# Attention scores of a conditioned transformer block: three bf16 parts on 97 to 100 rows, or two fp32r parts on two row tiles of 64

## The edit

q and k are split into two fp32r parts, and three products are kept (high by high, high by low, low by high). With the mask row and the three maxima rows that is 52 rows, so two heads fit on the 128 rows: one at row 0, one at row 64, each a row tile of 64. The uses go head by head (two query tiles of one head in one bank), and a pair of transposed scores is one head on each row tile. The rows of ones are set by fills of the whole stacks on VectorE and GpSimd instead of by transfers; the middle parts and GpSimd's low parts go; the rows of maxima are stored with two transfers per unit. The path for other masks is changed alike.

```diff
-ROWS = 100
-ONE_ROW, MAX_ROW = 96, 97
+ROWS = 52
+ONE_ROW, MAX_ROW = 48, 49
+ROW_TILE = 64
+PAIRS = H // 2
-Q_PARTS = (0, 1, 2, 0, 1, 0)
-K_PARTS = (0, 0, 0, 1, 1, 2)
+Q_PARTS = (0, 0, 1)
+K_PARTS = (0, 1, 0)
...
-                return nc.tensor.matmul(bank, at_head(qst[0:MAX_ROW, :, P * tile:P * (tile + 1)], 16 * b + 4 * g + i),
-                                        at_head(kst[0:MAX_ROW, :, b, :], 4 * g + i), start=True, stop=True)
+                at = ROW_TILE * (i % 2)
+                return nc.tensor.matmul(bank, of_head(qst, at, MAX_ROW, PAIRS * b + 2 * g + i // 2, slice(P * tile, P * (tile + 1))),
+                                        of_head(kst[:, :, b, :], at, MAX_ROW, 2 * g + i // 2, slice(0, KB)),
+                                        start=True, stop=True, tile_position=(at, 0))
...
-                for i in range(2 * pr, 2 * pr + 2):
-                    last = nc.tensor.matmul(PS[:, 2 * slot_ + i % 2, :],
-                                            at_head(kst[0:ROWS, :, b, P * kt:P * (kt + 1)], 4 * g + i),
-                                            at_head(qst[0:ROWS, :, BLK * half:BLK * (half + 1)], 16 * b + 4 * g + i),
-                                            start=True, stop=True)
+                for i in range(2):
+                    at = ROW_TILE * i
+                    last = nc.tensor.matmul(PS[:, 2 * slot_ + i, :],
+                                            of_head(kst[:, :, b, :], at, ROWS, 2 * g + pr, slice(P * kt, P * (kt + 1))),
+                                            of_head(qst, at, ROWS, PAIRS * b + 2 * g + pr, slice(BLK * half, BLK * (half + 1))),
+                                            start=True, stop=True, tile_position=(at, 0))
...
-                    for i in range(2):
-                        last = scores(PS[:, 4 + n % 3, KB * i:KB * (i + 1)], u // 4, u % 4, 2 * pr + i, qt)
+                    for j in range(2):
+                        last = scores(PS[:, 4 + n % 3, KB * j:KB * (j + 1)], u // 4, u % 4, 2 * pr + h, 2 * qq + j)
...
-                nc.tensor.matmul(PS[:, 7, P:BLK].rearrange("p (r t) -> p r t", r=3), identb[:, :],
-                                 identb[:, None, :].to_broadcast([P, 3, P]), start=True, stop=True)
+                nc.tensor.matmul(PS[:, 7, P:BLK].rearrange("p (r t) -> p r t", r=3), identb[0:ROW_TILE, :],
+                                 identb[0:ROW_TILE, None, :].to_broadcast([ROW_TILE, 3, P]), start=True, stop=True,
+                                 tile_position=(0, 0))
...
-                nc.vector.tensor_tensor(rest[:, n % 2, :], PS[:, bank_of[it], :], parts[:, 0, :],
-                                        ALU.subtract).then_inc(rest_done, 1)
-                if n < ITEMS_FIRST:
-                    dve.wait_ge(rest_done, n + 1)
-                    nc.vector.tensor_copy(parts[:, 1, :], rest[:, n % 2, :]).then_inc(mid_done, 1)
+                nc.vector.tensor_tensor(parts[:, 1, :], PS[:, bank_of[it], :], parts[:, 0, :],
+                                        ALU.subtract).then_inc(lo_done, 1)
...
-                sp.dma_start(qst[MAX_ROW:ROWS, 4 * u:4 * u + 4, :], nmT[:, u % 2, :]).then_inc(m_dma, 16)
+                for h in range(2):
+                    sp.dma_start(qst[ROW_TILE * h + MAX_ROW:ROW_TILE * h + ROWS, 2 * u:2 * u + 2, :],
+                                 nmT[48 * h:48 * (h + 1), u % 2, :].bitcast(F32)).then_inc(m_dma, 16)
...
+            nc.gpsimd.memset(kst[:, :, :, :], 1.0).then_inc(k_ones, 1)
+            for n in range(1, 4):
+                nc.gpsimd.memset(qst[:, 4 * n:4 * (n + 1), :], 1.0).then_inc(k_ones, 1)
...
+            nc.vector.memset(qst[:, 0:4, :], 1.0).then_inc(q_ones, 1)
...
-            def middle_parts(n):
-                n = SPLITS.index(ITEMS[n])
-                act.wait_ge(rest_done, n + 1)
-                nc.scalar.copy(parts_of(SPLITS[n])[:, 1, :], rest[:, n % 2, :]).then_inc(mid_done, 1)
```

More of the change, by code:

```diff
@@ L137, in cond_block @@
             r_qst = sb1("r_qst", [P, UNITS * 4 * S // 2], F32)
[L138 to L146, removed]
+            qst = view(r_qst, 0, [NB * PAIRS, S])
+            r_split = sb1("r_split", [P, 6144], F32)
+            ksp = view(r_split, 0, [KC, 2, NB * KB], F32R)
+            qsp = view(r_split, 2048, [2, 2, S], F32R)
+            numer = view(r_split, 4096, [S])
+            recips = view(r_split, 5120, [S])
+            kst = sb1("kst", [P, PAIRS, NB, KB], F32)
             vaug = sb1("vaug", [P, UNITS, KT, 4, 2 * D], F32)
@@ L200, in cond_block @@
         dve_step = sem("dve_step")
-        g_x, g_proj, g_hi, g_mid, g_lo, g_kdma = (sem(n) for n in ("g_x", "g_proj", "g_hi", "g_mid", "g_lo", "g_kdma"))
+        g_x, g_proj, g_hi, g_lo, g_kdma = (sem(n) for n in ("g_x", "g_proj", "g_hi", "g_lo", "g_kdma"))
         g_mx, g_red, g_min = (sem(n) for n in ("g_mx", "g_red", "g_min"))
@@ L253, in cond_block @@
             for s_ in range(2 * QT):
-                USES.append(("scores", u, s_ // 2, s_ % 2))
+                USES.append(("scores", u, s_ // 4, s_ // 2 % 2, s_ % 2))
                 if u and s_ == SPLIT_LAG - 1:
@@ L324, in project @@
                 for b in range(NB):
-                    sp.dma_start(kst[ONE_ROW:ONE_ROW + 1, :, b, :],
-                                 mbias[0:1, b:b + 1, bass.ds(kb * KB, KB)].to_broadcast([1, H, KB])).then_inc(g_kdma, 16)
+                    for at in (0, ROW_TILE):
+                        sp.dma_start(kst[at + ONE_ROW:at + ONE_ROW + 1, :, b, :],
+                                     mbias[0:1, b:b + 1, bass.ds(kb * KB, KB)].bitcast(F32).to_broadcast([1, PAIRS, KB])).then_inc(g_kdma, 16)
                 sp_wait(g_kdma, G_KDMA * (k + 1))
@@ L370, in general_pe @@
             pe.wait_ge(q_half, N_Q)
-            pe.wait_ge(rows_dma, 112)
+            pe.wait_ge(rows_dma, 64)
+            pe.wait_ge(v_evac, NB * KT)
             for v in range(4):
@@ L380, in general_pe @@
                 for b in range(NB):
-                    with pe.Fori(0, 4) as g:
+                    for g in range(4):
                         n = 2 * QT * UNITS * kb + 2 * QT * 4 * b + 2 * QT * g
                         pe.wait_ge(g_kdma, G_KDMA * kb + G_KDMA)
[L384 to L387, removed]
-                                for i in range(2):
-                                    last = scores(PS[:, 4 + pr, KB * i:KB * (i + 1)], b, g, 2 * pr + i, qt)
-                                last.then_inc(g_mx, 1)
+                        for m in range(2 * QT):
+                            qq, pr, h = m // 4, m // 2 % 2, m % 2
+                            if m >= 2:
+                                pe.wait_ge(g_red, n + m - 1)
+                            for j in range(2):
+                                last = scores(PS[:, 4 + h, KB * j:KB * (j + 1)], b, g, 2 * pr + h, 2 * qq + j)
+                            last.then_inc(g_mx, 1)
                         pe.wait_ge(g_red, n + 2 * QT)
@@ L503, in _, with stack_q @@
             sp.wait_ge(consts, 2)
+            sp.wait_ge(k_ones, 1)
             for b in range(NB):
-                sp.dma_start(kst[ONE_ROW:ONE_ROW + 1, :, b, :],
-                             mbias[0:1, b:b + 1, S - KB:S].to_broadcast([1, H, KB])).then_inc(rows_dma, 16)
-            def stack_q(b, c, products):
+                for at in (0, ROW_TILE):
+                    sp.dma_start(kst[at + ONE_ROW:at + ONE_ROW + 1, :, b, :],
+                                 mbias[0:1, b:b + 1, S - KB:S].bitcast(F32).to_broadcast([1, PAIRS, KB])).then_inc(rows_dma, 16)
+            def stack_q(b, c):
                 sp.wait_ge(lo_done, SPLITS.index(("q", b, c, 1)) + 1)
-                for n in products:
-                    sp.dma_start(qst[n:ONE_ROW:PRODUCTS, H * b + HC * c:H * b + HC * (c + 1), :],
-                                 qsp[:, (2 * b + c) % 3, Q_PARTS[n], :]).then_inc(q_dma[2 * b + c], 16)
+                sp.wait_ge(k_ones, 2 * b + c + 1)
+                pairs = slice(PAIRS * b + 4 * c, PAIRS * b + 4 * (c + 1))
+                for n in range(PRODUCTS):
+                    for at in (0, ROW_TILE):
+                        sp.dma_start(qst[at + n:at + ONE_ROW:PRODUCTS, pairs, :],
+                                     qsp[at:at + ROW_TILE, c, Q_PARTS[n], :].bitcast(F32)).then_inc(q_dma[2 * b + c], 16)
             def stack_q_half(half, signal):
-                at = slice(BLK * half, BLK * (half + 1))
-                for part, ready in enumerate((hi_done, mid_done, lo_done)):
+                cols = slice(BLK * half, BLK * (half + 1))
+                if half == 0:
+                    sp.wait_ge(q_ones, 1)
+                for part, ready in enumerate((hi_done, lo_done)):
                     sp.wait_ge(ready, SPLITS.index(("q", 0, 0, half)) + 1)
@@ L519, in stack_q_half @@
                         if Q_PARTS[n] == part:
[L520 to L524, removed]
+                            for at in (0, ROW_TILE):
```

(68 more changed lines are left out.)

105 lines of the change are left out of this document (52 added, 53 removed).

## The program it belongs to

```python
ada = silu(c @ ada1_w + ada1_b) @ ada2_w + ada2_b
shift_msa, scale_msa, gate_msa, shift_mlp, scale_mlp, gate_mlp = split(ada, 6, axis=1)
scores = einsum('bhnd,bhmd->bhnm', q, k) * scale
scores = where(mask, scores, -inf)
attn_out = einsum('bhnm,bhmd->bhnd', softmax(scores), v) ... @ proj_w + proj_b
x = x + gate_msa * modulate(layernorm(attn_out), shift_msa, scale_msa)
mlp_out = gelu(x @ fc1_w + fc1_b) @ fc2_w + fc2_b
x = x + gate_mlp * modulate(layernorm(mlp_out), shift_mlp, scale_mlp)
```

## Baseline

| | us |
|---|---|
| median of 3 runs | 249.87 (249.47 to 250.37) |
| profiled execution, its own time | 250.09 |
| its span in the trace | 248.3 |
| TensorE busy | 235.3 (95%) |
| VectorE busy | 185.3 (75%) |
| ScalarE busy | 133.7 (54%) |
| GpSimd busy | 70.7 (28%) |
| VectorE busy from 30 to 40 us (in front of the loop) | 8.77 |
| TensorE busy from 30 to 40 us | 9.31 |
| mean granted clock | 0.981 |

### Its profile

How to read it: one execution, slowest core, us unless ns; L and a number is a source line. 1 busy time by engine, 2 the same in 40 slices (tenths; PEclk the granted TensorE clock), 3 DMA queues, 4 the chain that set the end, 5 groups by cost and what they waited for, 6 DMA issues and landing times.

```text
span 248.3 us, 3737 instructions
## 1 busy us (share of the span) xinstructions
PE 235.3 (95%) x1318; PEld 146.3 (59%) x1318; DVE 185.3 (75%) x411; ACT 133.7 (54%) x186; POOL 70.7 (28%) x86
## 2 busy tenths in 40 slices
PE   6999997999999999999999999999999999999970
PEld 2447553344434343444435388888888888888870
DVE  3185998789878989889183259616869789799994
ACT  2143235377857789999764898105920393159100
POOL 0163143101030105664864002490101702131020
PEclk9999999799999999999999999999999999999995
DMA  6997987847692965770353054050000200020021
GB/s 177 299 231 190 247 159 172 255 124 220 225 300 88 289 186 243 155 202 5 107 138 110 1 157 110 0 169 3 0 0 4 84 0 0 3 84 0 30 102 48
DMA packets 20293, 30.53 MB, mean 123 GB/s; under 512 B 4117, under 2 KB 14253, under 8 KB 20142
## 3 DMA queue, kind: packets, MB, share of 16 engines
q1 hardware_dynamic: 19980, 30.17, 42.5%
q10 hardware_dynamic: 290, 0.07, 0.2%
HBM read 15.61 MB, written 6.43 MB: 89 GB/s over the span
## 4 chain that ended last, share of the span: by engine, by line
PE 81%; DVE 10%; DMA 3%; issue 3%; ACT 2%; POOL 0%; SPq 0%; ACTq 0%; POOLq 0%
PE PS L909 11%; PE PS L927 11%; PE PS L1084 11%; PE PS L916 10%; PE PS L1056 6%; PE PS L1058 6%; PE PS L1057 6%; PE PS L981 6%; PE PS L1087 5%; DVE nmax L1347 5%; PE PS L872 4%; DMA r_x<-in_xT 2%; ACT r_x L1190 2%; PE PS L859 1%; PE PS L876 1%
## 5 line engine op out<-in xcount | busy, mean ns | idle before, releaser
L1347 DVE TENSOR_REDUCE nmax<-PS 128x2 f32<-128x512 f32 x128 | 80.8, 685 | 12.3 <-PE PS L909 12.0
L1190 ACT ACTIVATE r_x<-PS 128x1024 f32<-128x1024 f32 x64 | 62.6, 1025 | 23.2 <-PE PS L916 22.5
L909 PE MATMUL PS<-kst,r_qst 97*128 97x256 bf16 x256 | 45.8, 277 | 1.5 <-DVE nmax L1347 1.5
L909 PEld LDWEIGHTS PS<-kst,r_qst 97*128 97x128 bf16 x256 | 21.2, 98 | 43.8 <-DVE nmax L1347 30.7
L1084 PE MATMUL PS<-w_parts,hidden_high 128*128 128x512 f32 x112 | 40.3, 400 | 0.0
L916 PE MATMUL PS<-r_qst,kst 100*128 100x512 bf16 x128 | 38.0, 384 | 0.8 <-DMA r_qst<-nmT 0.7
L1223 ACT ACTIVATE hidden<-PS,b1s 128x512 f32<-128x512 f32 x32 | 22.1, 689 | 28.5 <-PE PS L1058 26.1
L927 PE MATMUL PS<-r_x,vaug 128*32 128x512 f32 x256 | 34.5, 612 | 0.4 <-ACT r_x L1190 0.4
L754 POOL TENSOR_TENSOR nwt<-nwt,halves 128x4 f32<-128x4 f32 (+2 forms) x10 | 10.4, 1041 | 73.8 <-DVE nwt L1398 73.8
L1459 DVE TENSOR_TENSOR hidden_low<-hidden,hidden_high 128x512 fp32r<-128x512 f32 x32 | 23.3, 732 | 7.0 <-ACT hidden_high L1224 6.6
L1087 PE MATMUL PS<-w_parts,hidden_low 128*128 128x256 f32 x98 | 27.5, 281 | 0.0
(11 more groups left out here) (92 smaller groups left out, 321.3 us busy)
## 6 DMA issues: line engine op xcount, KB each, us to landing
r_qst<-r_split SPq DMA_DIRECT2D x18, 256.0 KB, 4.8
attention_rows<-r_ots SPq DMA_DIRECT2D x8, 512.0 KB, 2.9
r_x<-in_xT SPq DMA_DIRECT2D x4, 512.0 KB, 7.8
x_block<-in_x SPq DMA_DIRECT2D x4, 512.0 KB, 7.0
r_split<-attention_rows SPq DMA_DIRECT2D x4, 512.0 KB, 5.2
r_split<-reciprocals SPq DMA_DIRECT2D x4, 512.0 KB, 4.6
r_qst<-r_split SPq DMA_DIRECT2D x12, 128.0 KB, 3.2
kst<-r_split SPq DMA_DIRECT2D x12, 128.0 KB, 3.9
```

The source lines that it names most:

```text
L909: return nc.tensor.matmul(bank, at_head(qst[0:MAX_ROW, :, P * tile:P * (tile + 1)], 16 * b + 4 * g + i), at_head(kst[0:MAX_ROW, :, b, :], ...
L1190: nc.scalar.activation(probs[:, k % 4, :, :], PS[:, 2 * slot_:2 * slot_ + 2, :], ACT.Exp, scale=float(D) ** -0.5).then_inc(signal, 1)
L1347: nc.vector.tensor_reduce(nmax[:, u % 2, 2 * pr:2 * pr + 2, qt], PS[:, 4 + n % 3, :].rearrange("p (i t) -> p i t", i=2), AX.X, ALU.max, ne ...
```

## On the chip

New time over old: 1.0157, so slower.

| | before | after |
|---|---|---|
| median of 4 runs, us | 250.05 (249.47 to 250.37) | 253.95 (253.49 to 254.26) |
| profiled execution, its own time | 250.09 | 254.26 |
| its span in the trace | 248.3 | 252.4 |
| mean granted clock | 0.981 | 0.965 |

The ratio is 1.0157, with a 95% interval of 1.0132 to 1.0183: the change makes the kernel 3.9 us slower.

What follows compares the result with a forecast made beforehand. TensorE was taken to pace the loop of exponentials, with VectorE close behind and ScalarE the limit where it also casts weights. The sum was 249.9 - 4.5 (loop) + 0.5 (maxima transfers) = 245.9 us, range 241.0 to 251.5.

Steps and rivals of the forecast that it cites:

- The gain in the loop: Loop of exponentials: net 0.2 us less per period, in about 22 of some 27 periods, giving 4.5 us.
- more than 0.3 us a period can't come, because VectorE's maxima then fill the period: Loop of exponentials: VectorE, busy 9.69 of 11 us, caps the gain at 0.3 us a period.
- the two terms on TensorE: Loop, per period: overlapped pairs of transposed scores save 0.2 us; maxima lose 0.09 us and win perhaps 0.1 us back.
- other-side case: Row halves do not overlap, or the 1.2 GHz clock returns in the loop: about 253 us; slower had chance 0.23.
- The front: In front of the loop VectorE paces, 8.77 of 10 us, and keeps all its reductions; no change in time counted.
- The second maxima transfer: The maxima's rows leave in two transfers, some 0.5 us later; 0.5 us added to the time.
- The clock: Thinner use of the array may bring 1.2 GHz back in the loop for a few us; not in the sum.
- the strongest way to the other side: Halves fail to overlap so fp32r loads only add, or 1.2 GHz returns: about 253 us; slower had chance 0.23.

## Afterwards

### Why the prediction was wrong

The main cause of the measured outcome, 3.9 us slower (3.3 to 4.6 us, from the interval of the ratio), has two halves. The expected gain in the loop did not come, since VectorE's reductions, and its waits for scores between them, took over as the limit at once; and two losses stayed: 1.6 us in front of the loop, and 2.7 us behind the first value block, from a longer time at the 1.2 GHz clock. The forecast was 4.5 us less in the loop, 0.5 us more for a transfer, and nothing for the front or the clock.

**The gain in the loop (4.5 us forecast, none measured).** The forecast was that TensorE's work per two chunks would shrink by 0.2 us and the period with it, in 22 of 27 periods. TensorE's work did shrink, by more. With every VectorE reduction cut to half the keys, the period was 2.54 us with the change and 2.86 us without it. Those 0.32 us are the least that TensorE saved, since ScalarE was busy for 19.85 of 20.36 us at that shorter period. With the full reductions the period was 2.87 and 2.88 us, and the stretch from the fifth value block to the last before the output projection took 60.92 us in both kernels. The step that failed is "more than 0.3 us a period can't come, because VectorE's maxima then fill the period": it took VectorE's busy time for its limit (12% idle of 2.84 us is 0.3 us). VectorE was busy for 9.69 of 11 us in the stretch it read, and over eight periods of the kernel before for 20.74 of 23.06 us, 2.59 us a period and indeed 0.3 us below the period of 2.88. But 12% idle was not room: in the changed kernel VectorE did the same work (20.68 of 22.94 us) and still waited for scores, 0.28 us a period. That wait was put at nothing. It comes from the order: a bank freed by a reduction lets TensorE start the next maxima scores, these stand ahead of the value products in TensorE's fixed order, and the next reduction needs the scores behind those. In the changed kernel TensorE waits 0.40 us for a reduction right ahead of the value products, and VectorE then waits 0.23 us for the scores behind them. So a period with four reductions took 2.71 us (2.48 and 0.23), 0.14 us below the 2.85 us of before, and one with five took 3.30 to 3.40 us, more than the 3.15 us of before. That the two balance to exactly nothing is chance.

**The size of the two terms on TensorE.** With the fp32r parts but no row tiles the kernel took 259.9 us and the period was 3.13 us, so the operands, with whatever else the change brings to the loop, cost 0.25 us a period where 0.09 was forecast. Weight loads were taken to let a 256-column product start every 0.12 us, from a stretch of 256-column products alone; between 512-column products the four products took 0.145 us each. The Trainium skill ("TensorE: Matmul & The Clock Gate", section "Weight-path perf modes — Fast Weight Load (FWL) and DoubleRow") says that the fast load of 128 columns isn't on for FP32 inputs. The trace agrees: 0.19 us a load against 0.098 for bf16. The row tiles then gave back 0.26 us at the period with full reductions. With the reductions halved as well the period is 0.59 us below the one without row tiles (3.13 less 2.54; the kernel without row tiles was not run with halved reductions), so of TensorE's own time they save more than shows; maxima scores on one half run beside transposed scores on the other, 0.01 us apart, and not only the two heads of a pair 0.12 us apart. The forecast's other-side case, in which the halves do not overlap, did not happen.

**The front (forecast to be VectorE's pace, unchanged).** The period there grew from 4.21 to 4.59 us. With fp32r parts and no row tiles it was 4.35 us, so 0.24 us a period is the row tiles' and 0.14 us comes with the rest of the change. A score on a row tile starts 1.06 us after a pair of whole-array projection products begins, where a whole-array score started 0.86 us after it, and two such pairs stand in a period. VectorE, which did its six reductions of a period without a wait before, now waits 0.32 us for scores, so its pace alone no longer holds, and the last projection product starts 1.7 us late. The Trainium skill ("TensorEngine Tiling (Array Packing)", section "Key Properties") states that a change of tiling mode drains TensorE, without a price; these rows agree that a change costs time, 0.20 us for each pair of projection products with its changes in and out (half of it shows between the two products, which start 0.53 us apart and not 0.43, and half behind the second). The forecast put this cost at nothing.

**The second maxima transfer (0.5 us forecast).** The first transposed scores did come 2.7 us later, and part of this was a cast held by a buffer that the change shares. But with a third buffer for q's parts they started 0.5 us earlier, and the first value block and the time (254.3 us) stayed. The term of 0.5 us was off the path: nothing of it showed in the time.

**The clock (nothing in the sum, named as part of the other side).** At the loop's start the time at 1.2 GHz grew from 3.4 to 13.6 us. From the first to the fifth value block it took 13.1 us before and 15.7 us after. The runs of the kernel before give the same price in another way: one took 248.0 us at a mean clock of 0.995 and another 250.8 us at 0.977, so 0.016 of mean clock (0.981 less 0.965) is worth about 2.5 us, an estimate. It was foreseen as part of the strongest way to the other side, for about 253 us with an overlap that fails; the overlap held, and the clock and the front alone brought 254, so that the figure of 253 lies near is chance. Why the clock stays low longer isn't settled. With nine more identity products in the idle stretch ahead of the loop the clock still fell at 44.7 us; the traced execution did without the second low piece, but one of four with a third buffer and no filling was as fast (252.65 us at a mean clock of 0.977); with whole-array fp32r products the low stretch was 10 us in one piece. So neither the idle stretch alone nor the row tiles alone explain it. What the second low piece is worth was read from the trace without it: about 1.9 us of the 2.7.

### What to carry to other kernels

Before a shorter stage on one engine is counted as gain, make the engine behind it artificially short in both versions: here halved reductions showed that at least 0.32 us a period was saved and hidden. An engine that is 88% busy may have no slack left in a loop where two engines release each other in a fixed order: add its waits for the other engine to its work before calling the rest room. In this kernel the row tiles paid where tiled products followed each other (0.26 us a period), cost 0.24 us a period where they alternated with whole-array products, and had first to make good the 0.25 us that the 4-byte operands cost.

### What the runs showed that was not expected

- While GpSimd filled stacks with ones (until 15.7 us), two small casts on VectorE that took 0.17 and 0.22 us before took about 3.05 us each:

```profile
4.20 11.49 POOL L720 MEMSET r_qst<- 128x4096 f32 x3
12.66 3.05 DVE L1293 CAST maskc<-mask 128x16 f32<-128x16 uint8 x1
12.73 3.04 DVE L1294 CAST identb<-identf 128x128 bf16<-128x128 f32 x1
```

  The casts ended as the fills ended. Not every VectorE instruction was held: a subtraction of 512 columns at 12.05 us took 0.69 us, as before. It cost nothing here, since the first scores started at 21.96 us (22.05 before).
- With the kernel before and halved reductions, the clock stayed at 2.4 GHz through the whole start of the loop. That kernel gained 5.0 us (249.41 to 244.37) though its loop periods hardly changed (2.88 to 2.86 us): most of the gain is the front and the clock. Its first value block starts at 43.28 us instead of 46.96.
- The clock stood at 0.50 in front of the loop, from 28.8 to 32.3 us, in the kernel with paired projection products, though the records show TensorE busy for 2.77 of the 2.90 us ahead of it.
